# One bank fewer for scores, one more for transposes: two and three banks, each used in turn

## The chip, the cores and the metric

The kernel runs on one core of a Trainium2 chip. The metric is device time in microseconds (us) of one execution; the median of three runs stands for the kernel. TensorE (PE in the profile) multiplies and writes into PSUM, which has eight banks; VectorE (DVE), ScalarE (ACT) and GpSimd (POOL) work beside it, and SyncE (SP) issues DMA. An engine's instructions run in the order in which they are written, and engines wait for each other through semaphores.

## The reference, cut to what matters

Eight sequences of 512 tokens of 128 features go through half a feed-forward block, a block of attention, and half a feed-forward block again, each behind a layer norm and added to its input. The attention has 16 heads and three parts with the same queries: compressed keys (causal), 32 chosen tokens, and window keys (causal).

```
x = x + 0.5 * ffn(layernorm(x))
s = q @ k.T * scale;  masked where key > query          # per head, 512 x 512
a1 = softmax(s1) @ v1;  a2 = softmax(s2) @ vs;  a3 = softmax(s3) @ vw
out = g0 * a1 + g1 * a2 + g2 * a3                         # gates per sequence
x = x + out.reshape(B, T, 512) @ w_proj
x = x + 0.5 * ffn(layernorm(x))
```

The change concerns the two causal parts: their scores, the softmax over them, and the transposes of the probabilities that the product with the values needs.

## The kernel before, in words

The work is cut into 32 iterations: eight sequences (called batches in the code) times four groups of four heads. The text calls the iterations of a batch the first to the fourth. An iteration has 20 steps (`STEPS`, `NS`): ten for the compressed keys (part 0) and ten for the window keys (part 1). A step is one full bank of 512 columns of scores for 128 queries: one block of 512 keys, two of 256, or one of 128 and one of 384.

The life of a step n goes over four engines:

- TensorE, `score_step` (L594, then the mask by L599 or L602): writes the scores into a score bank. It first waits (`s_exp`) until the exponentials of the step that used that bank last are read out.
- VectorE, `max_step` (L1297 or L1302): the row maxima. ScalarE, `exp_step` (L818): one or two exponentials, each with its row sum read out (the row ACTIVATION_READ_ACCUMULATOR). The last of these frees the score bank.
- VectorE, `invert_step` (L1325), and GpSimd, `normalise_step` (L1007): the rows divided by their sums.
- TensorE, `transpose_step` (L615), four steps later (`T_LAG`): four transposes into a transpose bank. It waits for the normalised rows (`s_norm`) and for the copy out of the step that used the bank last (`s_ev`).
- VectorE (odd steps, L1312 or L1316) or ScalarE (even steps, L829 or L833), `move_step`, five steps later (`EV_LAG`): the copy out of the bank into `probs_t`. The products with the values (`weighted_values`, L626) read from there, at steps 6 and 16.

The order is written out by hand. On TensorE a slot n is: the slot's own extra work (projections, feed-forward of another batch, products with the values), the scores of step n, the transposes of step n - 4. VectorE's slot is: copy out, extras, maxima of n, inverses of n - 1. ScalarE's is: copy out, extras, exponentials of n. The extras of the first iteration of a batch hold, among others, the layer norm of the next batch (L1077 to L1100 on VectorE, whose root is taken by GpSimd at L970).

PSUM is shared out so: three banks for scores, two for transposes, two for everything else, one for the sums of the values. The table `S_BANK` names each step's score bank; the bank is used again two, three or four steps later (two at steps 5 and 15, four at steps 6 and 16, three elsewhere). `last_use` reads the step to wait for out of the table. A transpose bank is used again after two steps (`T_RING`).

Of the kernel before, what the change touches and what calls it, by code (L numbers as in the profile page):

```python
# [23 lines left out]
MASKED = -1e30  # L24
LOWEST = -3.0e38

P_RING, T_RING = 5, 2
T_LAG, EV_LAG = 4, 5
TOP8 = KEEP // 8
ITERS = B * G  # L30
# [12 lines left out]
STEPS = _steps()  # L43
NS = len(STEPS)
PV_OLD, PV_NEW = 6, 16
S_BANK = [0, 1, 2, 0, 1, 0, 2, 1, 0, 2, 1, 0, 2, 1, 0, 1, 2, 0, 1, 2]


def last_use(n):

    m = n - 1
    while S_BANK[m % NS] != S_BANK[n]:
        m -= 1
# [3 lines left out]
def parts(n):  # L57
    at = 0
    for a, h, qt in STEPS[n]:
        yield a, h, qt, at, (qt + 1) * 128  # L60
        at += (qt + 1) * 128


def vector_moves(n):
    return n % 2 == 1


def moved_by(n):
    return n // 2 + 1
# [55 lines left out]
def macaron_kernel(nc, x, wr_t, wk_t, wv_t, mu_r, mu_k, w_lat, w_gate, w_imp, g_q, g_kv,  # L125
                   wc, wq, wl, wp, ident_c, mask_c, block_c, iota_c, cosk_c, sink_c,
                   coskr_c, sinkr_c, out):
    with ExitStack() as ctx:
# [4 lines left out]
            return ctx.enter_context(nc.semaphore(name))  # L133

        bank = [ctx.enter_context(nc.psum_tensor(f"bank{i}", [128, 512], F32)) for i in range(8)]
        s_bank, t_bank, x_bank, o_bank = bank[0:3], bank[3:5], bank[5:7], bank[7]

        probs_t = sb("probs_t", [128, HG * PAIR])

# [1 line left out]
        def place(a, h, heads, qt):  # L141

            v = probs_t[:, h * PAIR:(h + heads) * PAIR].rearrange("p (j k q) -> p j k q", j=heads, q=128)
            if a == 0:
                return v[:, :, qt + 1:5 * qt + qt + 2:5, :]
            return v[:, :, 5 * qt:5 * qt + qt + 1, :]
# [159 lines left out]
        def loop_now(b, g):  # L306

            return Now(G * b + g, g, b, b + 1, NS * g, b)

        def last_now(g):  # L310
            it = ITERS - G + g
            return Now(it, g, B - 1, None, NS * g, B - 1, last=it == ITERS - 1)
# [158 lines left out]
        def _(pe):  # L471
# [107 lines left out]
            def score_step(now, n):  # L579
# [9 lines left out]
                if n == NS // 2:  # L589
                    pe.wait_ge(s_kwh, 16 * 3 * HG * (it + 1))  # L590
                o = s_bank[S_BANK[n]]
                qh = qh2[now.g % 2]
# [12 lines left out]
            def transpose_step(now, n):  # L605

                it = now.it
                pe.wait_ge(s_norm, it * NS + n + 1)
                m = n - T_RING
                if m >= 0 or not now.first:  # L610
                    pe.wait_ge(s_ev[vector_moves(m)], it * (NS // 2) + moved_by(m))
                o = t_bank[n % T_RING]
                p = n % P_RING * T
                for k in range(T // 128):
                    m = pe.transpose(o[:, k * 128:(k + 1) * 128], probs[:, p + k * 128:p + (k + 1) * 128], ident[:])  # L615
                m.then_inc(s_t, 1)
# [119 lines left out]
            def slots(now, some, scores=True):  # L736
                for n in some:
                    extras(now, n)
                    if scores:
                        score_step(now, n)  # L740
                    if n >= T_LAG or not now.first:
                        transpose_step(now, n - T_LAG)
# [41 lines left out]
            for b in range(B - 1):  # L784
                for g in range(G):
                    now = loop_now(b, g)
                    slots(now, range(CUT, NS))
                    slots(after(now), range(CUT))
            for g in range(G):
                now = last_now(g)  # L790
# [4 lines left out]
            for n in range(T_LAG):  # L795
                transpose_step(END, n - T_LAG)
# [8 lines left out]
        def _(act):  # L805
# [4 lines left out]
            def exp_step(now, n):  # L810
# [5 lines left out]
                for i, (a, h, qt, at, w) in enumerate(parts(n), 2 * n):  # L816
                    r = (a * HG + h) * NT + qt
                    m = act.activation(probs[:, p + at:p + at + w], s_bank[S_BANK[n]][:, at:at + w], ACT.Exp,  # L818
                                       bias=negmax[:, r:r + 1], accum_out=lsum[:, i:i + 1])
                m.then_inc(s_exp, 1)  # L820

            def move_step(now, n):

                act.wait_ge(s_t, now.it * NS + n + 1)
                rows = list(parts(n % NS))
                src = t_bank[n % T_RING]
                if len(rows) == 2 and rows[0][2] == rows[1][2]:
                    a, h, qt, _, _ = rows[0]
                    m = act.activation(place(a, h, 2, qt),  # L829
                                       src[:].rearrange("p (j k q) -> p j k q", j=2, q=128), ACT.Copy)  # L830
                else:
                    for a, h, qt, at, w in rows:
                        m = act.activation(place(a, h, 1, qt)[:, 0],  # L833
                                           src[:, at:at + w].rearrange("p (k q) -> p k q", q=128), ACT.Copy)
                m.then_inc(s_ev[False], 1)
# [86 lines left out]
            def slots(now, some):  # L922
                for n in some:
                    if (n >= EV_LAG or not now.first) and not vector_moves(n - EV_LAG):
                        move_step(now, n - EV_LAG)
                    extras(now, n)
                    exp_step(now, n)
# [22 lines left out]
            for b in range(B - 1):  # L950
                for g in range(G):
                    now = loop_now(b, g)
                    slots(now, range(CUT, NS))
                    slots(after(now), range(CUT))
            for g in range(G):
                now = last_now(g)
# [3 lines left out]
            now = Now(ITERS, 0, B)  # L960
            for n in range(EV_LAG):
                if not vector_moves(n - EV_LAG):
                    move_step(now, n - EV_LAG)
# [110 lines left out]
        def _(dve):  # L1074
# [215 lines left out]
            def max_step(now, n):  # L1290
                dve.wait_ge(s_s, now.it * NS + n + 1)
                rows = list(parts(n))
                src = s_bank[S_BANK[n]]
                if len(rows) == 2 and rows[0][2] == rows[1][2]:
# [10 lines left out]
            def move_step(now, n):  # L1305

                dve.wait_ge(s_t, now.it * NS + n + 1)
                rows = list(parts(n % NS))
                src = t_bank[n % T_RING]
                if len(rows) == 2 and rows[0][2] == rows[1][2]:  # L1310
                    a, h, qt, _, _ = rows[0]
                    m = dve.tensor_copy(place(a, h, 2, qt),  # L1312
                                        src[:].rearrange("p (j k q) -> p j k q", j=2, q=128))
                else:
                    for a, h, qt, at, w in rows:
                        m = dve.tensor_copy(place(a, h, 1, qt)[:, 0],  # L1316
                                            src[:, at:at + w].rearrange("p (k q) -> p k q", q=128))
                m.then_inc(s_ev[True], 1)
# [66 lines left out]
            def slots(now, some):  # L1385
                for n in some:
                    if (n >= EV_LAG or not now.first) and vector_moves(n - EV_LAG):
                        move_step(now, n - EV_LAG)
                    extras(now, n)
                    if now.made is not None:  # L1390
                        ahead(now, now.s0 + n)
                    max_step(now, n)
                    if n or not now.first:
                        invert_step(now, n - 1)
# [38 lines left out]
            for b in range(B - 1):  # L1433
                for g in range(G):
                    now = loop_now(b, g)
                    slots(now, range(CUT, NS))
                    slots(after(now), range(CUT))
            for g in range(G):
                now = last_now(g)
# [3 lines left out]
            now = Now(ITERS, 0, B)  # L1443
            invert_step(now, -1)
            for n in range(EV_LAG):
                if vector_moves(n - EV_LAG):
                    move_step(now, n - EV_LAG)
# [56 lines left out]
```

## Time and profile before

| | |
|---|---|
| runs | 1607.49, 1608.69, 1608.79 us; median 1608.69 |
| profiled execution, its own time | 1609.63 us |
| its span, first to last instruction | 1607.8 us |
| granted TensorE clock, mean | 0.995 |
| busy: PE, DVE, ACT, POOL | 1579.1, 1246.1, 973.3, 1337.0 us |
| chain that ended last | PE 70%, DVE 14%, POOL 12%, issue 2%, ACT 1% |
| costliest: transposes L615 | 386.1 us, x2560 |
| scores L594 | 668.2 us, x2048 |

Busy time is the union of an engine's instructions. A float32 matmul stands as two instructions, and neighbours overlap by their pipelining, so the distance from start to start tells more than the length of one. The third part of the page gives, for an instruction that started late, the idle time before it and what ended it. The granted clock is a share of TensorE's full 2.4 GHz.

### The profile page before, as it was taken

To read this page: it belongs to the slowest core of one execution; us is meant where nothing else is said; L and a number is where in the kernel's file an instruction comes from. 1 tells how busy PE (TensorE), PEld (TensorE's weight loads), DVE (VectorE), ACT (ScalarE), POOL (GpSimd) and SP (SyncE) were. 2 spreads that over 40 slices of the span, in tenths; PEclk is the share of its full clock that TensorE was granted. 3 is DMA by queue.
4 is the path that set the end of the run, shared out by engine and by line. 5 is a ranking of instruction groups with operands and counts; after the bars stand their busy time and mean duration, and the time that the engine had idled before them with its cause. 6 is when DMAs were issued, how large, how long until landed. Compare 5 with 4: busy or idle time off the path is not lost.

```text
span 1607.8 us, 31280 instructions
## 1 busy us (share of the span) xinstructions
PE 1579.1 (98%) x10164; PEld 1009.3 (63%) x10164; DVE 1246.1 (77%) x3407; ACT 973.3 (61%) x2936; POOL 1337.0 (83%) x1257
## 2 busy tenths in 40 slices
PE   8999999999999999999999999999999999999997
PEld 3566666666666666666666666666666665666663
DVE  5778877878778787878867888778877878777763
ACT  2466655756656666666666666666665756656663
POOL 1688888889888799888989889888888889889883
PEclk9999999999999999999999999999999999999998
DMA  3422232122322122221222222222232121322220
GB/s 94 109 60 56 53 90 53 49 59 54 86 60 51 52 76 67 56 60 43 76 73 53 58 60 74 58 59 53 53 93 51 52 60 50 89 73 58 64 55 7
DMA packets 78911, 100.31 MB, mean 62 GB/s; under 512 B 19360, under 2 KB 37024, under 8 KB 78752
## 3 DMA queue, kind: packets, MB, share of 16 engines
q1 hardware_dynamic: 77200, 97.36, 22.8%
q8 instruction: 84, 1.38, 0.4%
q10 hardware_dynamic: 1552, 0.95, 0.2%
q14 instruction: 75, 0.61, 0.1%
HBM read 27.99 MB, written 2.10 MB: 19 GB/s over the span
## 4 chain that ended last, share of the span: by engine, by line
PE 70%; DVE 14%; POOL 12%; issue 2%; ACT 1%; DMA 0%; POOLq 0%; DVEq 0%; ACTq 0%
PE bank L594 25%; PE bank L615 12%; PE bank L501 10%; POOL probs L1007 8%; PE bank L497 7%; PE bank L626 7%; DVE negmax L1302 2%; PE bank L599 2%; PE bank L637 2%; DVE probs_t L1316 1%; POOL heads L977 1%; DVE negmax L1297 1%; POOL heads L975 1%; DVE p L1287 1%; PE bank L719 1%
## 5 line engine op out<-in xcount | busy, mean ns | idle before, releaser
L1007 POOL TENSOR_SCALAR probs<-probs,linv 128x256 f32<-128x256 f32 (+3 forms) x1024 | 1121.7, 1108 | 207.8 <-DVE linv L1325 202.2
L818 ACT ACTIVATE probs<-bank,negmax 128x256 f32<-128x256 f32 (+3 forms) x1024 | 534.2, 526 | 500.6 <-DVE negmax L1302 393.3
L594 PE MATMUL bank<-heads 96*128 96x128 f32 (+3 forms) x2048 | 668.2, 438 | 0.2 <-issue 0.2
L1302 DVE TENSOR_REDUCE negmax<-bank 128x1 f32<-128x128 f32 (+2 forms) x768 | 367.1, 505 | 148.6 <-PE bank L602 94.7
L594 PEld LDWEIGHTS bank<-heads 96*128 96x128 f32 x2048 | 318.5, 190 | 165.7 <-issue 137.6
L615 PEld LDWEIGHTS bank<-ident,probs 128*128 128x128 f32 x2560 | 288.4, 141 | 173.6 <-issue 131.2
L615 PE MATMUL bank<-ident,probs 128*128 128x128 f32 x2560 | 386.1, 273 | 9.2 <-ACT probs_t L833 3.0
L818 ACT ACTIVATION_READ_ACCUMULATOR probs<-bank,negmax 128x1 f32 x1024 | 202.6, 198 | 0.0
L1316 DVE COPY probs_t<-bank 128x512 f32<-128x512 f32 (+2 forms) x384 | 179.5, 495 | 2.2 <-PE bank L615 2.2
L833 ACT ACTIVATE probs_t<-bank 128x128 f32<-128x128 f32 (+2 forms) x384 | 159.7, 454 | 1.8 <-PE bank L615 1.8
L1297 DVE TENSOR_REDUCE negmax<-bank 128x2 f32<-128x512 f32 x128 | 87.8, 686 | 57.1 <-PE bank L599 56.9
L599 PE MATMUL bank<-mask_b,ident_b 128*128 128x256 bf16 x384 | 105.5, 275 | 0.0
L1325 DVE RECIPROCAL linv<-lsum 128x2 f32<-128x2 f32 (+1 forms) x640 | 97.7, 153 | 1.8 <-ACT probs L818 1.4
L501 PE MATMUL bank<-xtb,wcw_s 128*128 128x512 f32 x192 | 98.9, 597 | 0.0
L501 PE MATMUL bank<-nqb,wq_s 96*128 96x512 f32 x186 | 95.8, 596 | 1.5 <-DVE p L1287 1.5
L975 POOL TENSOR_TENSOR heads<-heads 128x512 f32<-128x512 f32 x64 | 81.6, 1275 | 8.4 <-DVE heads L1266 8.4
L977 POOL TENSOR_TENSOR heads<-heads 128x512 f32<-128x512 f32 x64 | 87.5, 1366 | 0.0
L626 PE MATMUL bank<-probs_t,vw 128*32 128x512 f32 (+3 forms) x1024 | 77.7, 445 | 0.8 <-DVE probs_t L1316 0.8
L626 PE MATMUL bank<-probs_t,v 128*32 128x512 f32 (+3 forms) x1024 | 75.5, 436 | 0.0
L808 ACT ACTIVATE p2t<-bank 128x512 f32<-128x512 f32 x64 | 38.0, 593 | 46.0 <-PE bank L637 46.0
L602 PEld LDWEIGHTS bank<-mask_b,ident_b 128*128 128x128 bf16 x256 | 24.8, 97 | 61.4 <-issue 61.4
L599 PEld LDWEIGHTS bank<-mask_b,ident_b 128*128 128x128 bf16 x384 | 37.5, 98 | 37.2
(166 smaller groups left out, 1846.2 us busy)
## 6 DMA issues: line engine op xcount, KB each, us to landing
heads<-heads SPq DMA_DIRECT2D x768, 64.0 KB, 2.0
wcs_s<-in_wc SPq DMA_DIRECT2D x32, 256.0 KB, 2.7
wcw_s<-in_wc SPq DMA_DIRECT2D x32, 256.0 KB, 2.7
heads<-k_out SPq DMA_DIRECT2D x128, 64.0 KB, 2.0
wq_s<-in_wq SPq DMA_DIRECT2D x32, 144.0 KB, 2.5
heads<-m_ck SPq DMA_DIRECT2D x32, 128.0 KB, 2.0
x_all<-in_x SPq DMA_DIRECT2D x8, 256.0 KB, 4.2
wp_s<-in_wp SPq DMA_DIRECT2D x32, 64.0 KB, 2.0
```

What stands on the lines that cost most here:

```text
L497: m = pe.matmul(o[:, n * 128:(n + 1) * 128], src[:, n * 128:(n + 1) * 128], w, start=True, stop=True)
L501: ended(pe.matmul(begin(now, name, d)[:], w, src, start=True, stop=True), name)
L594: pe.matmul(o[:, at:at + w], qh[:, h * T + qt * 128:h * T + w], (k1h, kwh)[a][:, h * T:h * T + w], start=(at == 0), stop=False)
L599: m = pe.matmul(blocks[:, ends[0]:ends[1] + 1:ends[1] - ends[0], :], ident_b[:], mask_b[:, None, :].broadcast_to([128, 2, 128]), start=Fal ...
L615: m = pe.transpose(o[:, k * 128:(k + 1) * 128], probs[:, p + k * 128:p + (k + 1) * 128], ident[:])
L626: m = pe.matmul(o_bank[32 * h:32 * h + 32, k * 128:T], v[:, k * 128 + 32 * h:k * 128 + 32 * h + 32], keys_of(a, h, k), start=False, stop=( ...
L818: m = act.activation(probs[:, p + at:p + at + w], s_bank[S_BANK[n]][:, at:at + w], ACT.Exp, bias=negmax[:, r:r + 1], accum_out=lsum[:, i:i ...
L833: m = act.activation(place(a, h, 1, qt)[:, 0], src[:, at:at + w].rearrange("p (k q) -> p k q", q=128), ACT.Copy)
L1007: m = pool.tensor_scalar(cols, cols, linv[:, i + j:i + j + 1], None, ALU.mult)
L1297: m = dve.tensor_reduce(negmax[:, r:r + NT + 1:NT], src[:].rearrange("p (j k) -> p j k", j=2), axis=AX.X, op=ALU.max, negate=True)
L1302: m = dve.tensor_reduce(negmax[:, r:r + 1], src[:, at:at + w], axis=AX.X, op=ALU.max, negate=True)
L1316: m = dve.tensor_copy(place(a, h, 1, qt)[:, 0], src[:, at:at + w].rearrange("p (k q) -> p k q", q=128))
```

## The change

The score banks become banks 0 and 1, used in turn; so every score bank is used again two steps later. The transpose banks become banks 2, 3 and 4, used in turn; a bank is used again three steps later. As 20 is no multiple of 3, the transposes' bank is now counted over all steps of all iterations. Nothing else changes: no instruction is added or taken away, and each engine has the same order.

```
-P_RING, T_RING = 5, 2
+P_RING, T_RING = 5, 3

-S_BANK = [0, 1, 2, 0, 1, 0, 2, 1, 0, 2, 1, 0, 2, 1, 0, 1, 2, 0, 1, 2]
+S_BANK = [0, 1] * (NS // 2)

-        s_bank, t_bank, x_bank, o_bank = bank[0:3], bank[3:5], bank[5:7], bank[7]
+        s_bank, t_bank, x_bank, o_bank = bank[0:2], bank[2:5], bank[5:7], bank[7]

-                o = t_bank[n % T_RING]                            # transpose_step, TensorE
+                o = t_bank[(now.it * NS + n) % T_RING]

-                src = t_bank[n % T_RING]                          # move_step, ScalarE and VectorE
+                src = t_bank[(now.it * NS + n) % T_RING]
```

The values that the waits compare with follow from `last_use` and `T_RING`. TensorE's order at steps 18 and 19 of the first iteration of a batch and step 0 of the second, with bank numbers and the semaphores waited for, in the kernel before:

```order
L594 MATMUL bank1<-heads 128x512 [waits s_exp]
L602 MATMUL bank1<-mask_b,ident_b 128x128
L615 MATMUL bank3<-ident,probs 128x128 [waits s_ev_scalar,s_norm]
...
L594 MATMUL bank2<-heads 128x128 [waits s_exp]
...
L615 MATMUL bank4<-ident,probs 128x128 [waits s_ev_vector,s_norm]
...
L594 MATMUL bank0<-heads 128x128 [waits s_qh,s_k1h,s_exp]
```

The same place in the changed kernel:

```order
L594 MATMUL bank0<-heads 128x512 [waits s_exp]
L602 MATMUL bank0<-mask_b,ident_b 128x128
L615 MATMUL bank3<-ident,probs 128x128 [waits s_ev_vector,s_norm]
...
L594 MATMUL bank1<-heads 128x128 [waits s_exp]
...
L615 MATMUL bank4<-ident,probs 128x128 [waits s_ev_scalar,s_norm]
...
L594 MATMUL bank0<-heads 128x128 [waits s_qh,s_k1h,s_exp]
```

The scores of step 18 wait for the exponentials of step 16 where they waited for step 15, those of step 19 for step 17 instead of 16, and those of step 0 for step 18 instead of 17. The transposes wait for a copy out of one step earlier, which the other of the two copying engines does.

## Rows read from the trace of the kernel before

**Rows 1.** The page, busy time: engine, us, share of the span, instructions.

```profile
PE 1579.1 (98%) x10164; PEld 1009.3 (63%) x10164; DVE 1246.1 (77%) x3407; ACT 973.3 (61%) x2936; POOL 1337.0 (83%) x1257
```

**Rows 2.** Waits of PE: line, waited for, us in total, times, longest.

```profile
PE bank L615 <- ACT probs_t L833: 3.0, 10, 0.7
...
PE bank L615 <- ACT probs_t L829: 2.4, 7, 0.4
```

**Rows 3.** Timeline, PE, 845 to 876: start, us, operation, count, idle before and releaser.

```profile
851.30 0.63 PE L615 MATMUL bank<-ident,probs 128*128 128x128 f32 x4 [0.26 <-ACT probs_t L833]
...
852.62 1.03 PE L594 MATMUL bank<-heads 96*128 96x128 f32 x4
...
860.29 1.02 PE L594 MATMUL bank<-heads 96*128 96x512 f32 x2
861.15 0.22 PE L602 MATMUL bank<-mask_b,ident_b 128*128 128x128 bf16 x1
...
868.97 1.03 PE L594 MATMUL bank<-heads 96*128 96x256 f32 x4
...
870.68 1.02 PE L594 MATMUL bank<-heads 96*128 96x512 f32 x2
```

**Rows 4.** Timeline, ACT, the same stretch.

```profile
850.56 0.59 ACT L833 ACTIVATE probs_t<-bank 128x512 f32<-128x512 f32 x1
...
852.09 0.23 ACT L818 ACTIVATION_READ_ACCUMULATOR probs<-bank,negmax 128x1 f32 x1
...
860.90 0.19 ACT L818 ACTIVATION_READ_ACCUMULATOR probs<-bank,negmax 128x1 f32 x1
...
869.28 0.20 ACT L818 ACTIVATION_READ_ACCUMULATOR probs<-bank,negmax 128x1 f32 x1
...
870.90 0.19 ACT L818 ACTIVATION_READ_ACCUMULATOR probs<-bank,negmax 128x1 f32 x1
```

**Rows 5.** Timeline, DVE, the same stretch.

```profile
858.22 1.46 DVE L1100 TENSOR_SCALAR m_xn<-m_xin,m_mv,m_rstd 128x128 f32<-128x128 f32 x4 [3.00 <-POOL m_rstd L970]
...
862.13 0.68 DVE L1302 TENSOR_REDUCE negmax<-bank 128x1 f32<-128x512 f32 x1
...
875.02 0.76 DVE L1302 TENSOR_REDUCE negmax<-bank 128x1 f32<-128x128 f32 x2 [0.51 <-PE bank L599]
```

**Rows 6.** Timeline, all engines, 897 to 901.

```profile
898.94 0.20 ACT L818 ACTIVATION_READ_ACCUMULATOR probs<-bank,negmax 128x1 f32 x1
...
899.08 1.03 PE L594 MATMUL bank<-heads 96*128 96x128 f32 x4
```

**Rows 7.** Timeline, all engines, 996 to 1010.

```profile
997.02 0.20 ACT L818 ACTIVATION_READ_ACCUMULATOR probs<-bank,negmax 128x1 f32 x1
...
997.21 1.14 PE L594 MATMUL bank<-heads 96*128 96x128 f32 x4
...
1005.25 0.22 PE L602 MATMUL bank<-mask_b,ident_b 128*128 128x128 bf16 x1
...
1005.50 0.69 DVE L1302 TENSOR_REDUCE negmax<-bank 128x1 f32<-128x512 f32 x1 [2.93 <-PE bank L602]
...
1009.03 0.20 ACT L818 ACTIVATION_READ_ACCUMULATOR probs<-bank,negmax 128x1 f32 x1
...
1009.08 1.03 PE L594 MATMUL bank<-heads 96*128 96x128 f32 x4
```

**Rows 8.** Timeline, all engines, 1561 to 1565, in the last iteration.

```profile
1562.06 1.03 PE L594 MATMUL bank<-heads 96*128 96x256 f32 x4
...
1563.04 0.20 ACT L818 ACTIVATION_READ_ACCUMULATOR probs<-bank,negmax 128x1 f32 x1
```

**Rows 9.** Stretches: length, busy of PE, PEld, DVE, ACT, POOL, granted clock, DMA.

```profile
40.00:42.00 2.00, 0.74 (x4) 0.13 (x2) 1.97 (x2) 0.08 (x1) 2.00 (x1) 1.00 0.43 106
44.00:46.00 2.00, 2.00 (x10) 1.83 (x8) 0.42 (x4) 0.00 (x0) 0.00 (x0) 0.50 0.47 111
860.00:872.00 12.00, 11.65 (x60) 7.16 (x58) 11.86 (x40) 9.01 (x26) 10.59 (x13) 1.00 0.17 52
```

More of the change, by code:

```diff
@@ L1308, in move_step @@
                 rows = list(parts(n % NS))
-                src = t_bank[n % T_RING]
+                src = t_bank[(now.it * NS + n) % T_RING]
                 if len(rows) == 2 and rows[0][2] == rows[1][2]:
```

## The prediction

> **What bounds the kernel now.** I read the busy times first: TensorE is busy 98% of the span, GpSimd 83%, VectorE 77%, ScalarE 61% [rows 1]. So whatever delays TensorE is paid in full, and little can be gained on it. Next the waits, which bound the gain: TensorE idles ahead of transposes for a copy out on ScalarE 3.0 + 2.4 = 5.4 us in the whole run [rows 2]. A wait of a score step for its bank is no large group there. Last the timelines of TensorE, ScalarE and VectorE side by side for one batch, the fifth. The question for each step is how long before its scores the exponentials of the step two before it were read out. Before, most steps asked only about the step three before.
>
> **The price of a wait.** Step 15 of each iteration already has distance two. Its scores start at 852.62 [rows 3]; the row sum of step 13 is read out at 852.09 + 0.23 = 852.32 [rows 4]. That is 0.30, the shortest distance that any score step has to the step that frees its bank, in all 640. From below: a transpose starts at 851.30 [rows 3] after its copy out ended at 850.56 + 0.59 = 851.15 [rows 4], so 0.15. I take 0.30, since it is the same wait on the same line and a score step has its weights to load after the wait; 0.15 is kept for the range. A step is then short by: end of the exponentials two steps before, plus 0.30, minus the start of its scores.
>
> **The third transpose bank** takes away 5.4 us of idle time [rows 2] at two or three places of a batch. One is 851.30 with 0.26, between a delayed step 14 and step 15 [rows 3]. I cost it at nothing, since at each of these places a score step that is short by more stands right beside it: what TensorE gains at the transposes it waits at the scores. No instruction is added on any engine, and no DMA moves.
>
> **The second score bank instead of three** adds the waits. By the subtraction above 103 of the 640 steps are short, 57 us together. They don't add up, and the working is which of them do. A delay of TensorE stays until the end, because TensorE is never ahead of its work. The next short step waits only for its own shortage plus the delay that the exponentials two steps before have taken on. Where VectorE was behind anyway, or waited for GpSimd, they have taken on none. I go through the batch from one place to the next at which VectorE waits for TensorE and so takes on TensorE's whole delay.
>
> *From step 7 of the first iteration to step 6 of the second.* VectorE waits 3.00 us for GpSimd's root, to 858.22 [rows 5]. The maxima of step 16 stand behind that in its queue, so what TensorE lost earlier in the iteration doesn't delay them. The exponentials of step 16 end at 860.90 + 0.19 = 861.09 [rows 4]; step 18 starts at 860.29 [rows 3] and is short by 1.10. Its mask moves from 861.15 to 862.25. The maxima start 0.25 behind a mask (1005.25 to 1005.50, [rows 7]), here at 862.50 instead of 862.13 [rows 5]: VectorE is 0.37 late from here on, as its queue has no gap until step 4. Step 2 starts at 868.97 [rows 3]; the exponentials of step 0 end at 869.48 [rows 4]: short by 0.81, with the 0.37 a delay of 1.18. Step 3 starts at 870.68, the exponentials of step 1 end at 871.09: 0.71 + 0.37 = 1.08. The transposes between the two lose a small wait of their own, which brings TensorE's 1.18 below that, and 1.08 is what remains. At 875.02 VectorE waits for TensorE again [rows 5], and everything is 1.08 later.
>
> *To step 6 of the third iteration.* Step 14 starts at 899.08; the exponentials of step 12 end at 898.94 + 0.20 = 899.14 [rows 6]: 0.36. Step 12 is short by less, but VectorE is behind there and passes nothing on. So 0.36.
>
> *To step 6 of the fourth.* No step is short: 0.
>
> *To step 6 of the next batch's first.* Step 14 is short by 997.02 + 0.20 + 0.30 - 997.21 = 0.31. At 1005.50 VectorE waits 2.93 us for TensorE, so the exponentials of steps 16 and 17 are 0.31 late too. Step 19 is short by 1009.03 + 0.20 + 0.30 - 1009.08 = 0.45 [rows 7]. They add: 0.76.
>
> A batch loses 1.08 + 0.36 + 0 + 0.76 = 2.20 us; the iterations repeat from batch to batch, so seven batches lose 15.4. The last batch has none to prepare and other slots. Gone through in the same way it loses 3.4; its largest shortage is step 12 of the last iteration, 1563.24 + 0.30 - 1562.06 = 1.48 [rows 8], part of which the transposes there give back. The first iteration, with its pipeline empty, loses 0.4. Together 19.2 us. On the profiled execution, 1609.63 us (span 1607.8 and 1.83 around it), that is 1628.8. The median of the runs is 0.94 lower, so I predict 1628.
>
> With 0.15 in place of 0.30 the four stretches are 0.78, 0.21, 0 and 0.46, 1.45 a batch; with the ends in proportion 12.7 us, 1621.
>
> **A rule that speaks against the change.** TensorE's clock in this trace: between 40 and 42 us it was busy 0.74 of 2 us, and from 44 to 46 us the granted clock was 0.50, the 1.2 GHz level; from 860 to 872 us, with waits of transposes in the stretch, it was 1.00 [rows 9]. The Trainium skill, "TensorE: Matmul & The Clock Gate", section "A second HAM failure mode: psum-queue depth-cycling", tells of a kernel in which cycling through PSUM banks left TensorE small idle times so often that its clock swung between the levels. By that rule the new waits would cost more than their length; the trace agrees so far only in that long idle time came before a low clock, and shows no fall for waits of this kind. What it would cost is the third rival.
>
> **The rivals.**
> - *The waits take each other's place, and it is faster.* If a score step can be let go nearly as early as its scores stood before, the new waits fall where TensorE waited for the same copies, and the 5.4 us [rows 2] are the gain: 1608.7 - 5.4 = 1603. It decides at a shortage of step 18 no larger than the idle time right behind it (0.4 is the longest for L829, [rows 2]) and none at steps 2, 14 and 19. For it speaks that both waits hang on the same late ScalarE and VectorE; against it 1.10 and 0.81, far more than the price of a wait can be wrong by.
> - *The delays all add.* If VectorE and ScalarE take on every delay at once, without slack, the 57 us of shortages less the 5.4 are paid: 1608.7 + 51.6 = 1660. Against it the 3.00 us that VectorE waits for GpSimd [rows 5].
> - *The clock falls.* If each of the three clusters of waits of a batch brought a stretch like the one at 44 us, 2 us at half speed, each would cost 1 us: 8 x 3 x 1 = 24 more, 1652. Against it the clock of 1.00 beside waits of the same length [rows 9].
> - *Nothing that can be measured.* The exponentials are moved early enough by something I overlook, or the gain and the waits cancel: 1609.
>
> **How the numbers follow.** Forecast 0.76, adding delays 0.10, falling clock 0.03, faster 0.06, nothing 0.05. The range goes from 1614, below the 0.15 price since ScalarE and VectorE may absorb more than I followed, to 1648, part of the way to the adding delays; it leaves out the faster case, no change, the clock and the upper half of the adding delays, less than 0.2 together. A measurement of this kernel tells 0.2%, 3.2 us, from no change. Slower then has 0.89, same 0.05, faster 0.06.
>
> **What the profile after would show.** Waits of the scores L594 for ScalarE's L818 of about 1.1 us before step 18 of each batch's first iteration and about half a us before steps 2 and 3 after it; none in the third iteration of a batch. The waits of L615 for L829 and L833 gone. The period of a batch (from the first score of one to that of the next) longer by about 2.2 us, about half of it in the first iteration and the start of the second. The granted clock at 1.00 throughout. I am wrong if the waits of L594 are there and the period of the batch grows by 5 us or more (delays add, or the clock falls), or if they stay under 0.5 us and it doesn't grow (the price of a wait, or the exponentials' place, was wrong).

## The result: slower by 0.84%, and where the time went

The changed kernel's median is 1621.62 us over 4 runs (1620.47 to 1624.63), beside 1608.74 over 4 of the kernel before (the three above and one of 1610.57): a ratio of 1.0084 (95% interval 1.0068 to 1.0100; the two medians alone give 1.0080). By the medians that is 12.9 us more. Of the profiled executions the span grew from 1607.8 to 1618.9 us, 11.1 us.

The page of the changed kernel, busy times and the costliest group of scores (columns as in [rows 1]; of the group: busy us, mean ns of one, idle time ahead of it and what ended most of that):

```profile
PE 1587.3 (98%) x10164; PEld 1009.4 (62%) x10164; DVE 1243.1 (77%) x3407; ACT 973.8 (60%) x2936; POOL 1336.9 (83%) x1257
...
L594 PE MATMUL bank<-heads 96*128 96x128 f32 (+3 forms) x2048 | 677.2, 443 | 10.5 <-ACT probs L818 6.2
```

Against [rows 1] TensorE has 8.2 us more of busy time with the same number of instructions, and the others hardly change. The scores alone have 9.0 more: 677.2, where the table of before had 668.2. So the cost doesn't stand in the idle column alone. The waits of TensorE in the changed kernel:

```profile
PE bank L594 <- ACT probs L818: 6.2, 17, 0.5
PE bank L615 <- POOL probs L1007: 3.3, 6, 1.1
```

The waits of transposes for a copy out, 5.4 us in [rows 2], are gone, and waits of scores for exponentials stand there instead. Read alone, these two views would say that 6.2 took the place of 5.4 and little happened. The timeline says more. TensorE in the fifth batch of the changed kernel, the same place as [rows 3], now 5.7 to 6.6 us later:

```profile
847.91 1.03 PE L594 MATMUL bank<-heads 96*128 96x128 f32 x4
848.78 0.28 PE L599 MATMUL bank<-mask_b,ident_b 128*128 128x256 bf16 x1
...
856.44 1.14 PE L594 MATMUL bank<-heads 96*128 96x128 f32 x4 [0.50 <-ACT probs L818]
857.41 0.28 PE L599 MATMUL bank<-mask_b,ident_b 128*128 128x256 bf16 x1
857.52 0.60 PE L615 MATMUL bank<-ident,probs 128*128 128x128 f32 x4
...
866.86 1.12 PE L594 MATMUL bank<-heads 96*128 96x512 f32 x2 [0.21 <-ACT probs L818]
867.82 0.22 PE L602 MATMUL bank<-mask_b,ident_b 128*128 128x128 bf16 x1
867.88 0.60 PE L615 MATMUL bank<-ident,probs 128*128 128x128 f32 x4
...
875.55 1.13 PE L594 MATMUL bank<-heads 96*128 96x256 f32 x4
876.52 0.28 PE L599 MATMUL bank<-mask_b,ident_b 128*128 128x256 bf16 x1
...
877.18 1.11 PE L594 MATMUL bank<-heads 96*128 96x512 f32 x2
```

847.91 is step 10 of the first iteration, which doesn't wait. The others are steps 14 and 18 of it and steps 2 and 3 of the second. ScalarE in the same stretch, the read-outs for which steps 14, 18, 2 and 3 wait:

```profile
856.18 0.20 ACT L818 ACTIVATION_READ_ACCUMULATOR probs<-bank,negmax 128x1 f32 x1
...
866.61 0.19 ACT L818 ACTIVATION_READ_ACCUMULATOR probs<-bank,negmax 128x1 f32 x1
...
875.30 0.20 ACT L818 ACTIVATION_READ_ACCUMULATOR probs<-bank,negmax 128x1 f32 x1
...
876.92 0.19 ACT L818 ACTIVATION_READ_ACCUMULATOR probs<-bank,negmax 128x1 f32 x1
```

Two things can be read off. First, a waiting step starts 0.05 to 0.07 us after the read-out: 856.44 - 856.38, 866.86 - 866.80, 875.55 - 875.50, 877.18 - 877.11. Second, its mask follows 0.96 or 0.97 after its start (856.44 to 857.41; 866.86 to 867.82; 875.55 to 876.52). That of step 10 follows 0.87 after (847.91 to 848.78), and that of step 18 followed 0.86 after in [rows 3]. The row itself shows it too: a length of 1.11 to 1.14 instead of 1.02 or 1.03. The weight loads (PEld) show where the 0.10 comes from. Step 14 in the kernel before, then in the changed one:

```profile
849.79 0.53 PEld L594 LDWEIGHTS bank<-heads 96*128 96x128 f32 x4
849.90 1.03 PE L594 MATMUL bank<-heads 96*128 96x128 f32 x4
```

```profile
856.43 0.52 PEld L594 LDWEIGHTS bank<-heads 96*128 96x128 f32 x4 [0.74 <-ACT probs L818]
```

Before, the first load ran 0.11 ahead of the scores, beside the transposes. Now it waits for the same read-out and starts with the scores (856.43 and 856.44). So a wait costs 0.05 before the start and 0.10 within the scores, 0.15 in all. The 0.10 counts as busy time, which is where most of the 9.0 us went: 96 of the 640 steps are longer in this way, by 8.9 us together.

VectorE in the same stretch, which answers [rows 5]:

```profile
863.93 1.46 DVE L1100 TENSOR_SCALAR m_xn<-m_xin,m_mv,m_rstd 128x128 f32<-128x128 f32 x4 [2.51 <-POOL m_rstd L970]
...
868.08 0.69 DVE L1302 TENSOR_REDUCE negmax<-bank 128x1 f32<-128x512 f32 x1
```

The long wait for GpSimd's root is still there, and TensorE's delay at step 14 went into it: the wait is 2.51 where it was 3.00, and L1100 starts 863.93 - 858.22 = 5.71 later, as did all of this iteration up to step 11 (5.72). The maxima of step 18 are 868.08 - 862.13 = 5.95 later, so VectorE is 0.24 late from there on.

At the end of the batch, steps 14 and 19 of the fourth iteration, which answer [rows 7] (TensorE, then ScalarE's read-out):

```profile
1004.12 1.14 PE L594 MATMUL bank<-heads 96*128 96x128 f32 x4
...
1016.20 1.14 PE L594 MATMUL bank<-heads 96*128 96x128 f32 x4
...
1015.95 0.20 ACT L818 ACTIVATION_READ_ACCUMULATOR probs<-bank,negmax 128x1 f32 x1
```

Step 19 starts 7.12 later than in [rows 7] and is 1.14 long instead of 1.03, so 7.22 in all. Step 14 starts 6.91 later, but was 1.14 long already.

The granted clock, two stretches of 12 us with the new waits in them (columns as in [rows 9]):

```profile
848.00:860.00 12.00, 11.50 (x59) 7.29 (x58) 10.42 (x34) 8.35 (x27) 9.89 (x10) 1.00 0.16 38
866.00:878.00 12.00, 11.70 (x56) 6.87 (x55) 11.71 (x39) 9.11 (x26) 10.65 (x12) 1.00 0.17 48
...
43.00:1595.00 1552.00, 1536.17 (x9927) 985.56 (x9926) 1208.79 (x3303) 959.90 (x2911) 1326.95 (x1243) 1.00 0.23 62
```

From 43 to 1595 us, with all of the new waits up to the last scores in it, it stayed at 1.00, the 2.4 GHz level. Over the span it was 0.998, as it was lower for a few us ahead of the first scores and in the tail.

From the first scores of each batch to those of the next the time grew by 1.61, 1.30, 1.31, 1.49, 1.50, 1.47 and 1.28 us, unrounded 9.95 together; the last batch took 2.37 more up to its last scores, and the tail behind these 1.23 less. That is 9.95 + 2.37 - 1.23 = 11.1 us. The shorter tail goes with the granted clock, 0.87 there in the kernel before and 0.94 in the changed one (before, then after):

```profile
1576.50:1607.80 31.30, 20.93 (x119) 10.67 (x117) 10.51 (x32) 7.19 (x16) 6.91 (x7) 0.87 0.03 9
```

```profile
1588.50:1618.90 30.40, 20.18 (x121) 10.64 (x121) 10.55 (x33) 7.19 (x16) 7.03 (x7) 0.94 0.03 9
```

It differs from run to run: in a second profile of the changed kernel the tail is 0.44 shorter instead of 1.23. Up to the last scores this one has 12.3 us more.

### The profile page after: what moved, and what is told of

Same layout as the page of the kernel before. It is cut to its first block, busy times and chain, and to the rows that moved or that the text cites. A ratio compares the mean times of both kernels' runs of the same rounds, so it can differ in the third digit from the quotient of the medians.

```text
span 1618.9 us, 31279 instructions
## 1 busy us (share of the span) xinstructions
PE 1587.3 (98%) x10164; PEld 1009.4 (62%) x10164; DVE 1243.1 (77%) x3407; ACT 973.8 (60%) x2936; POOL 1336.9 (83%) x1257
## 4 chain that ended last, share of the span: by engine, by line
PE 73%; DVE 12%; POOL 11%; issue 2%; ACT 1%; DMA 0%; POOLq 0%; DVEq 0%; ACTq 0%
PE bank L594 27%; PE bank L615 12%; PE bank L501 10%; POOL probs L1007 7%; PE bank L497 7%; PE bank L626 7%; DVE negmax L1302 2%; PE bank L599 2%; PE bank L637 2%; POOL heads L977 1%; PE bank L491 1%; DVE probs_t L1316 1%; PE bank L719 1%; POOL heads L975 1%; DVE negmax L1297 1%
## 5 line engine op out<-in xcount | busy, mean ns | idle before, releaser
L594 PE MATMUL bank<-heads 96*128 96x128 f32 (+3 forms) x2048 | 677.2, 443 | 10.5 <-ACT probs L818 6.2
L615 PEld LDWEIGHTS bank<-ident,probs 128*128 128x128 f32 x2560 | 289.0, 141 | 161.2 <-issue 118.5
L615 PE MATMUL bank<-ident,probs 128*128 128x128 f32 x2560 | 384.6, 273 | 3.3 <-POOL probs L1007 3.3
L833 ACT ACTIVATE probs_t<-bank 128x128 f32<-128x128 f32 (+2 forms) x384 | 159.5, 453 | 1.5 <-PE bank L615 1.5
```

What stands on the lines that cost most here:

```text
L594: pe.matmul(o[:, at:at + w], qh[:, h * T + qt * 128:h * T + w], (k1h, kwh)[a][:, h * T:h * T + w], start=(at == 0), stop=False)
L833: m = act.activation(place(a, h, 1, qt)[:, 0], src[:, at:at + w].rearrange("p (k q) -> p k q", q=128), ACT.Copy)
```

## The experiments

Theory: the loss is the shortage between the exponentials of two steps before and the start of the scores, at 0.15 for a wait; only the twelve short steps of a batch matter, the bank itself costs nothing, and the third transpose bank gives nothing. Against it stood: the third transpose bank gives back several us; neighbouring banks disturb each other; many small waits cost something at every step. Each ratio below stands against runs of the kernel before on the same chip at the same time. The growth is of a batch, from first scores to first scores, the mean over the six batches from the second to the seventh, by the traces of that kernel and of the one before.

| kernel | ratio (95%) | growth of a batch, us |
|---|---|---|
| changed kernel | 1.0084 (1.0068 to 1.0100) | 1.39 |
| the same, run again | 1.0071 (1.0057 to 1.0084) | 1.31 |
| score banks only (s2_t2) | 1.0060 (1.0045 to 1.0075) | 1.43 |
| wait only, banks as before (wait2_all) | 1.0063 (1.0049 to 1.0076) | 1.44 |
| wait at steps 1, 2, 3, 18, 19 (wait2_late) | 1.0045 (1.0030 to 1.0060) | 1.08 |
| wait at steps 12, 14 (wait2_mid) | 1.0021 (1.0012 to 1.0030) | 0.27 |
| wait at the other steps (wait2_rest) | 0.9996 (0.9987 to 1.0005) | 0.01 |
| changed, transposes first (after_swap) | 1.0029 (1.0019 to 1.0040) | 0.32 |
| changed, normalise at 18 (after_norm18) | 1.0093 (1.0079 to 1.0107) | 1.61 |
| before, normalise at 18 (before_norm18) | 1.0038 (1.0024 to 1.0052) | 0.71 |
| changed, normalise at 17 (after_norm17) | 1.0053 (1.0041 to 1.0066) | 0.99 |
| before, normalise at 17 (before_norm17) | 0.9978 (0.9969 to 0.9987) | -0.66 |
| changed, both moves (swap_norm17) | 0.9985 (0.9976 to 0.9994) | -0.35 |

**Half the change: scores with two banks, transposes keep two.**

```
-S_BANK = [0, 1, 2, 0, 1, 0, 2, 1, 0, 2, 1, 0, 2, 1, 0, 1, 2, 0, 1, 2]
+S_BANK = [0, 1] * (NS // 2)
```

> The score banks are 0 and 1 in turn as in the change; the transposes keep two banks (3 and 4), bank 2 is unused. Theory: the whole loss is the scores' wait for the exponentials two steps before, and the third transpose bank gives nothing back, since a score step that is short by more stands beside each of its three waits of a batch: 1621.6, within 1.5 of the changed kernel. Rival: the third transpose bank gives back the 5.4 us of idle time that it removes, and the scores cost 18: 1627.

1620.03 us, 1.0060. TensorE's waits in it:

```profile
PE bank L594 <- ACT probs L818: 6.1, 17, 0.5
```

The same waits as in the changed kernel, and the waits for L829 and L833 are gone here too, with two transpose banks. So the third bank is not what removed them: the scores, now late beside each of these places, gave the copies time. Beside two score banks it gives nothing that can be told. What it would give beside three no run shows: that takes nine banks (3 + 3 + 2 + 1), and there are eight.

**The wait without the banks.** Every step waits for the step two before it, though at most steps its bank was free a step earlier.

```
-                used_by = last_use(n)
+                used_by = n - 2
```

> The kernel before with its three score banks and two transpose banks, but each score step waits for the exponentials two steps before, whichever bank it writes. Theory (the wait alone costs): equal to the run with two banks of each kind, some 1621.6, within 1.5. Rival (the banks themselves matter, as TensorE writes a bank just after or beside the one that VectorE or ScalarE reads): nearer to 1608.7 than to 1621.6.

1620.98 us, 1.0063. With three score banks and two transpose banks the whole loss is there. So it is the wait, and no disturbance between banks was seen.

**The wait in parts.** The same line, with the wait for n - 2 only at the steps named and `last_use(n)` elsewhere.

```
+                used_by = n - 2 if n in (0, 4, 5, 6, 7, 8, 9, 10, 11, 13, 15, 16, 17) else last_use(n)   # wait2_rest
+                used_by = n - 2 if n in (1, 2, 3, 18, 19) else last_use(n)                               # wait2_late
+                used_by = n - 2 if n in (12, 14) else last_use(n)                                        # wait2_mid
```

> The kernel before; only the 13 steps that are not short in its trace (0, 4 to 11, 13, 15, 16, 17) wait for the exponentials two steps before. Theory (only a shortage costs): no change, 1608.7 within 1.5. Rival (a wait on a more recent exponential costs at every step, by weights that are loaded later): 13 of 20 parts of the loss, 1617.

> The kernel before; only steps 1, 2, 3, 18 and 19 wait for the exponentials two steps before. With a price of 0.15 per wait: 0.73 a batch around step 18 of the first iteration and step 3 of the second, 0.3 at step 19 of the fourth, 1.03 x 7 and 1.6 in the last batch: 8.8, so 1617.5. Rival (delays add within an iteration, so the steps before them count too and little is left without steps 12 and 14): under 1613.

> The kernel before; only steps 12 and 14 wait for the exponentials two steps before. Theory (delays before step 16 of a batch's first iteration are absorbed, since VectorE then waits for GpSimd's root and the transposes' own waits shrink): nothing there, 0.37 a batch in the second and fourth iterations and about 1 in the last batch, 3.6 in all: 1612.3. Rival (they are not absorbed): 0.9 more a batch, 1618.

The steps that are not short cost nothing: 0.9996, and 0.01 us a batch. The late steps cost 0.45%, some 7.2 us of the 8.8 expected. The steps 12 and 14 cost 0.21%, 3.4 us of the 3.6 expected, and none of that in the first iteration: there steps 12 to 14 put TensorE 0.81 us behind, and by step 19 it has all of it back at transposes that had waited anyway, while VectorE, waiting for the root, passed none of it on. The parts add up to the whole: 1.08 + 0.27 + 0.01 = 1.36 a batch against 1.44.

**Give the exponentials more time.** At the twelve short steps of a batch TensorE makes the transposes of step n - 4 ahead of the scores of step n.

```
+EARLY = {(0, 12), (0, 14), (0, 18), (0, 19), (1, 1), (1, 2), (1, 3), (1, 12), (1, 14),
+         (3, 12), (3, 14), (3, 19)}
...
+                    early = (now.g, n) in EARLY and not now.first
+                    if early:
+                        transpose_step(now, n - T_LAG)
...
-                    if n >= T_LAG or not now.first:
+                    if not early and (n >= T_LAG or not now.first):
```

> The changed kernel; at the twelve short steps of a batch (12, 14, 18, 19 of the first iteration, 1, 2, 3, 12, 14 of the second, 12, 14, 19 of the fourth) TensorE does the transposes ahead of the scores, so that each score step asks 0.44 us later for its bank. Theory (only the time between the exponentials and the scores counts): the shortages under 0.44 vanish and the loss of a batch falls from about 1.4 to about 0.4: 1612 to 1614. Rival (the loss is the waits as such, their number and the weights that they hold back, or VectorE takes on the later scores as a delay): 1619 or more.

1613.37 us, 1.0029, as expected. Moving four transposes, 0.44 us, of TensorE ahead of a short step takes away 1.07 of the 1.39 us of a batch, with the same banks and the same instructions.

**Take away VectorE's wait for the root.** The wait of [rows 5] holds back the maxima of steps 16 to 18. The normalising of the next batch's rows (L1100) is moved two steps later, its transposes and their copy out one step later. VectorE also gets a wait for its own normalising, ahead of the layer norm that writes into the same buffer next.

```
-                if s == 16:
+                if s == 18:
                     normalise(c, m_xin, m_xn, m_mv, m_rstd, S1)
...
-MADE = {18: ["a_xt"], 24: ["a_r"], ...
+MADE = {19: ["a_xt"], 24: ["a_r"], ...
...
                 if s == 19:
+                    if now.made is not None:
+                        dve.wait_ge(M["xn"], now.made + 1)
```

> The changed kernel; in the first iteration of a batch VectorE takes the next batch's normalisation at step 18 instead of 16, its transposes and their copy at step 19 instead of 18, so that VectorE no longer waits 3 us for GpSimd's root ahead of the maxima of step 16. Theory (that wait makes steps 18, 19, 1, 2 and 3 short): their loss of 0.73 in seven batches goes, 1616.5. Rival (VectorE's amount of work sets those shortages): 1621, or slower if the transposes at step 19 now wait for the normalised rows.

> The kernel before with the same move of the normalisation. Theory: the transposes' waits at step 18 of the first and step 2 of the second iteration of a batch (0.51 and 0.16 by starts) go, 7 x 0.67: 1604. Rival: no change, 1608.7, if VectorE's amount of work sets them.

Both missed: 1624.54 us (1.0093) and 1615.11 us (1.0038). The second is slower than without the move. The first isn't told from the changed kernel by its ratio (1.0071 and 1.0084), but its batch grows by 1.61 us where that one's grows by 1.31 and 1.39. VectorE in the kernel before with this move, then TensorE:

```profile
863.45 1.70 DVE L1100 TENSOR_SCALAR m_xn<-m_xin,m_mv,m_rstd 128x128 f32<-128x128 f32 x4
```

```profile
865.20 0.66 PE L491 MATMUL bank<-ident,m_xn 128*128 128x128 f32 x4 [1.26 <-DVE m_xn L1100]
```

VectorE's wait is gone, as meant, but TensorE now waits 1.26 us for the rows themselves. They are made one step too late for their transposes.

**The same, one step earlier** (`if s == 17`).

> The kernel before; VectorE takes the next batch's normalisation at step 17 instead of 16 of a batch's first iteration (one step earlier than in the runs before, where TensorE then waited for it at step 19), its transposes and their copy stay at step 19. Theory (the 3 us that VectorE waits for GpSimd's root at step 16 make the steps after it late): the transposes' waits at step 18 and at step 2 of the next iteration go, 0.67 x 7: 1604. Rival (VectorE's amount of work sets them, or TensorE still waits for the normalised rows at step 19): 1608.7 or more.

> The changed kernel with the same move. Theory: the shortage of step 18 goes, that of step 19 is still 0.3 to 0.4, as the maxima of step 17 now stand behind the normalisation, and those of steps 1 to 3 shrink by the 0.5 or so that VectorE is earlier: 0.3 to 0.4 of the 0.73 stay, 1619. Rival: unchanged, 1621.6, or slower.

Now VectorE doesn't wait for the root, and TensorE doesn't wait for the rows. VectorE in the kernel before with this move, then TensorE from step 17 to step 19 of the first iteration:

```profile
856.61 1.34 DVE L1100 TENSOR_SCALAR m_xn<-m_xin,m_mv,m_rstd 128x128 f32<-128x128 f32 x4
```

```profile
857.36 1.02 PE L594 MATMUL bank<-heads 96*128 96x512 f32 x2
858.23 0.22 PE L602 MATMUL bank<-mask_b,ident_b 128*128 128x128 bf16 x1
858.28 0.61 PE L615 MATMUL bank<-ident,probs 128*128 128x128 f32 x4
858.73 0.60 PE L491 MATMUL bank<-ident,m_xn 128*128 128x128 f32 x4
859.16 1.03 PE L594 MATMUL bank<-heads 96*128 96x128 f32 x4
```

The transposes stand 0.05 behind the mask, where [rows 3] have 0.57 between the mask at 861.15 and the transposes at 861.72. On the kernel before it gives 1607.40 us, 0.9978 (0.9969 to 0.9987): the only change tried that makes the three-bank kernel faster. The gain is smaller than expected (1604). Of the 0.66 us a batch, some 0.45 come at the places meant, where 0.67 was expected; 0.22 come in the third iteration, by the effect of the last section, and were not expected. On the changed kernel it gives 1618.95 us, 1.0053 where that has 1.0071 and 1.0084: a gain of 0.2 to 0.3%, with an interval that touches that of the first of these two, and 0.99 us a batch in place of 1.31 and 1.39. It is still slower than the kernel before, as expected.

**Both moves on the changed kernel.**

> The changed kernel with both edits: the transposes ahead of the scores at the twelve short steps, and the normalisation at step 17. Theory: the 0.34 a batch that the swap left in the first iteration and the start of the second goes, and only the last batch keeps some: 1611. Rival (the two edits take away the same wait, or the later normalisation costs something of its own): 1613.4 or more.

1607.49 us, 0.9985 (0.9976 to 0.9994), better than the 1611 expected: with this order of the work, two score banks do as well as three did in the kernel before. It is no better than the move alone with three banks (0.9978).

**The changed kernel again,** to set it beside the half change.

> The changed kernel once more with five rounds, as the run with two transpose banks came out at 1.0060 of the kernel before and the changed one, measured apart, at 1.0084, though both grow by 1.4 us a batch in their profiles. Theory (the third transpose bank neither gives nor costs anything): 1.006 to 1.007 of the kernel before. Rival (it costs 2 to 4 us outside the batches): 1.008 or more.

1622.60 us, 1.0071 (1.0057 to 1.0084), over the half change's 1.0060 by less than either interval. Beside two score banks, the third transpose bank can't be told from nothing, in either direction.

## Why the prediction was right in its direction and most of its places, and off in the price of a wait

Predicted were 1628 us and slower; measured were 1621.6, inside the range and below its middle. 19.2 us were forecast and 11.1 came in the profile. The difference of 8.1 is 15.4 + 0.4 - 9.95 = 5.9 in the first seven batches, 3.4 - 2.37 = 1.0 in the last, and 1.2 in the tail, which was not in the sum and goes with the clock.

*The price of a wait: the step that failed.* It was taken as 0.30, from step 15; it measures 0.15. The 0.30 was no price. TensorE of the kernel before, just ahead of that step:

```profile
851.76 1.02 PE L719 MATMUL bank<-p2t,vbd 128*128 128x512 f32 x2
```

It is busy until 852.78, and the scores of step 15 that stand at 852.62 in [rows 3] follow it without a gap. They did not wait for the exponentials, so the shortest distance among the steps bounds the price from above and is not it. The length in the row said so too: 1.03, while [rows 7] hold a scores row of 1.14, whose weight load starts with it:

```profile
997.21 0.52 PEld L594 LDWEIGHTS bank<-heads 96*128 96x128 f32 x4
```

The transposes' 0.15, which the prediction kept as its lower end, was the right value. The argument against it (a score step has its weights to load after the wait) is true, but that load is the 0.10 and the rest is 0.05. With 0.15 the prediction gave 12.7 us and 1621; up to the last scores the trace has 9.95 + 2.37 = 12.3. That these are so close is in part luck, as the table shows: 0.19 that was not foreseen stands against 0.05 and 0.10 too much.

*Which delays add up.* Right in the main. By stretch of the fifth batch, in us:

| stretch | predicted | with 0.15 | measured |
|---|---|---|---|
| to step 6 of the second iteration | 1.08 | 0.78 | 0.73 |
| to step 6 of the third | 0.36 | 0.21 | 0.22 |
| to step 6 of the fourth | 0 | 0 | 0.19 |
| to the next batch | 0.76 | 0.46 | 0.36 |

In the first, step 14 jumps to 856.44 - 849.90 = 6.54 from 5.72 (849.90 is its start before). The transposes behind it are only 857.52 - 851.30 = 6.22 later, since their wait of [rows 3] went. Step 18 starts 6.57 later and counts 6.67 with its 0.10, which is 0.95 over 5.72: the 1.10 forecast less 0.15. Step 3 is left with 0.86, of which 0.13 is given back at an idle time ahead of step 5. This is as worked out, with the wait for the root in VectorE's queue absorbing the jump at step 14. But the waits that a reader sees are not those forecast: 0.50 before step 14, not 1.1 before step 18, because TensorE was already late there.

*No wait in the third iteration.* Missed in part: in four of the first seven batches, this one among them, step 19 waits there, for a reason given in the last section. It is 0.19 in each.

*To the next batch.* 0.10 less than even the low price gives, and [rows 7] show why: step 14 was 1.14 long before, so it had paid the 0.10 for its weights already (its load starts with it, as shown above), and only its start moved. The row was read, its length was not.

*The third transpose bank at nothing.* Right, with s2_t2 at 1.0060 beside 1.0071 and 1.0084, and for the reason given: the idle time ahead of the transposes went without it. *The last batch* was forecast at 3.4 and took 2.37 more; at the price of 0.15, in proportion, it would have been 2.2.

*The rivals.* The faster case decided at a shortage of step 18 below 0.4; that step is 0.95 short. The adding delays fell with wait2_mid, whose jump of the first iteration was absorbed whole. No change at all is outside the interval, which begins at 1.0068. The falling clock is refuted by the 1.00 from 43 to 1595 us. The Trainium skill, "TensorE: Matmul & The Clock Gate", section "A second HAM failure mode: psum-queue depth-cycling", tells of a kernel whose clock swung as banks were cycled and TensorE had frequent small idle times. The trace doesn't agree here: banks are cycled, the idle times are there, and the clock stayed at 1.00.

Another rule bears on the third bank. The trace first: in the kernel before, TensorE idled 17 times ahead of L615 for a copy out [rows 2]. These times went with two transpose banks as with three, once the scores had two. The Trainium skill, "Perfetto Trace Analysis", section "Optimization Strategy", says that a gap which keeps coming back on the engine that should be full can mean too little PSUM for the next tile. Here another bank gave nothing beside two score banks, and moving VectorE's wait took away the gap behind step 18 with the banks as they were (from 0.57 to 0.05), so the late copy was a cause by itself.

## What to carry to other kernels

Where one engine is full, price a new wait by the shortage at the steps that are short, and follow each delay only to the next place at which the other engine was waiting anyway. Take the price of the wait itself from a row that really waited (idle time before it, and a longer row), never from the shortest distance seen, and look at the length of a row to see whether it has paid already. Buffers that are taken away can be had back by order: 0.44 us of other work ahead of each of the few short steps gave back most of what the third score bank had been worth.

## What was not expected of the hardware

A wait in a full stream of matmuls is cheap and sits where it isn't looked for: 0.05 us ahead of the scores and 0.10 inside them, counted as busy. The list of waits names 17 waits with 6.2 us, while each batch loses time at about twelve steps.

VectorE and GpSimd, side by side, took one of two sets of times. In the third iteration, between the root and the scores of step 18, four instructions of VectorE (L1197 to L1205) run beside GpSimd's normalising. VectorE in the kernel before, then in the changed one:

```profile
959.42 0.56 DVE L1197 TENSOR_TENSOR m_latn<-m_lat,m_rms 128x384 f32<-128x384 f32 x1
...
960.40 0.28 DVE L1205 TENSOR_TENSOR m_latn<-m_kr 128x128 f32<-128x128 f32 x1
```

```profile
966.10 0.73 DVE L1197 TENSOR_TENSOR m_latn<-m_lat,m_rms 128x384 f32<-128x384 f32 x1
...
967.46 0.28 DVE L1205 TENSOR_TENSOR m_latn<-m_kr 128x128 f32<-128x128 f32 x1
```

They take 1.26 us, from 959.42 to 960.68, or 1.64, from 966.10 to 967.74. GpSimd's first normalising beside them, before and then after:

```profile
959.38 1.00 POOL L1007 TENSOR_SCALAR probs<-probs,linv 128x128 f32<-128x128 f32 x1
```

```profile
966.05 0.61 POOL L1007 TENSOR_SCALAR probs<-probs,linv 128x128 f32<-128x128 f32 x1
```

It is 1.00 in the first case and 0.61 in the second: what one engine loses the other gains. GpSimd starts first in both, by 0.04 and 0.05 us. The short form for VectorE stands in all seven such places of the kernel before, of wait2_rest and of the changed kernel's second profile; the long form in four of seven in the first profile of the changed kernel and in all seven of before_norm17. In the long form the exponentials of step 17 are 0.38 late, and the changed kernel waits at step 19; in before_norm17, where no score waits for them, the transposes have their rows earlier and 0.22 us is gained. The Trainium skill, "Perfetto Trace Analysis", section "Optimizing Scalar/DVE Operations", says that the two engines share a read port of SBUF. The rows agree that one's work is longer beside the other's; that it is the port no run here shows. What decides between the two forms stays open.

Runs of one kernel also differ by some 4 us either way: the kernel before ranged from 1606.35 to 1614.47 us in 21 runs beside one another. In the profiles such differences lie at the two ends: in the tail, as above, and in the first batch, whose growth was 1.61 in one profile of the changed kernel and 4.43 in the other, while later batches repeat within some 0.2 us. The first batch's difference is the granted clock. TensorE's first scores and those of step 2, in the first profile and then in the second, and the same stretch of either:

```profile
50.39 1.11 PE L594 MATMUL bank<-heads 96*128 96x128 f32 x4 [2.65 <-issue]
...
54.14 1.03 PE L594 MATMUL bank<-heads 96*128 96x256 f32 x4
```

```profile
51.26 2.05 PE L594 MATMUL bank<-heads 96*128 96x128 f32 x4 [2.79 <-issue]
...
58.00 1.03 PE L594 MATMUL bank<-heads 96*128 96x256 f32 x4
```

```profile
50.50:57.30 6.80, 6.80 (x30) 4.02 (x31) 4.44 (x11) 3.40 (x12) 2.73 (x3) 1.00 0.20 63
```

```profile
50.50:57.30 6.80, 6.04 (x11) 3.00 (x12) 2.27 (x5) 1.02 (x4) 0.00 (x0) 0.50 0.23 67
```

At 0.50, the 1.2 GHz level, the first scores take 2.05 us in place of 1.11, and two steps later the second profile has fallen 2.99 us further behind (from 0.87 to 3.86), which covers the 2.82 between 4.43 and 1.61. From 43.7 to 50.5 us, ahead of the fall, TensorE was busy 4.05 of 6.80 us; in the first profile it was busy 4.20 of 7.00 from 43 to 50 and the clock stayed. So what decides it stays open. Differences of 0.1 or 0.2% between two kernels are therefore better read from the batches in the middle than from the whole time.
